# Two of six reloaded mixing matrices move to the row spectra's buffer, and are issued first

## The edit

`rowspec` (four banks of 512 elements) gives two further buffers of one set each, slots 10 and 11. Sets 0 and 1 of the last spectrum are loaded into them, as soon as both row turns of spectrum 3 are done. The loads of the last spectrum are then issued in the order of the table: 0, 1, 4, 5, 2, 3, where it was 4, 5, 0, 1, 2, 3. Sets 4 and 5 keep their buffers (those of sets 12 and 13), and sets 2 and 3 go to the buffers of sets 14 and 15, where they went to those of sets 8 and 9. The order of the mixing stays.

```diff
+        rowspec = sb("rowspec", [P, 4, BANK])
+        rbuf += [rowspec[:, 2 * i:2 * i + 2, :].rearrange("p s k -> p (s k)") for i in range(2)]
         rset = [t.rearrange("p (g w m) -> p g w m", g=4, w=2) for t in rbuf]
         stat = sb("stat", [P, 2, SETS, 4, 32])
-        rowspec = sb("rowspec", [P, 4, BANK])
...
                 elif at < SETS:
                     pool.wait_ge(main_full, UNITS + max(1, at))
+                elif slot >= RING + R_ALIAS:
+                    pool.wait_ge(rows_turned, 2 * 4)
                 else:
                     pool.wait_ge(main_full, 2 * UNITS)
                 nc.gpsimd.dma_start(rbuf[slot], ins["R"][at // SETS // 2, :, set_at(at)]).then_inc(r_in[slot], 16)
...
-            for at in range(4 * SETS):
-                if r_loaded(at):
-                    load_r(at)
+            for at in range(3 * SETS):
+                load_r(at)
+            for s in LAST_LOADS:
+                load_r(3 * SETS + LAST_ORDER.index(s))
...
-LAST_LOADS = {4: 2, 5: 3, 0: 4, 1: 5, 2: 8, 3: 9}
+LAST_LOADS = {0: RING + R_ALIAS, 1: RING + R_ALIAS + 1, 4: 2, 5: 3, 2: 4, 3: 5}
```

## The program it belongs to

```python
def _L3_conv_ref(x, R_real, R_imag, W, b):        # KX = KY = 32
    R = R_real + 1j * R_imag
    D = dct_matrix(nY)
    v = jnp.moveaxis(x, -1, -3)
    v = jnp.einsum('kn,bcxn->bcxk', D, v)
    v = jnp.fft.rfft(v, axis=-2, norm='ortho')
    vt = v[..., :KX, :KY]
    vt = jnp.einsum('ijab,ejab->eiab', R, vt)
    spec = jnp.zeros((B, dv, nXf, nY), dtype=vt.dtype).at[..., :KX, :KY].set(vt)
    u = jnp.fft.irfft(spec, n=nX, axis=-2, norm='ortho')
    u = jnp.einsum('kn,bcxk->bcxn', D, u)
    v_out = jnp.moveaxis(u, -3, -1)
    w = x @ W.T + b
    return jax.nn.relu(v_out + w)
...
x = x + _L2_conv_ref(_gn(x), L2_conv_R_real, L2_conv_R_imag, L2_conv_W, L2_conv_b)
x = x + _L3_conv_ref(_gn(x), L3_conv_R_real, L3_conv_R_imag, L3_conv_W, L3_conv_b)
```

## Baseline

| | |
|---|---|
| time, median of 3 runs (lowest to highest) | 422.98 us (422.1 to 425.39) |
| profiled execution, its own time | 423.32 us |
| its span, the slowest core (core 3) | 421.7 us |
| TensorE busy (matmuls), VectorE, ScalarE, GpSimd | 338.2, 265.4, 179.9, 82.5 us |
| DMA share and rate, core 3, 340 to 350 us | 0.24, 94 GB/s |
| the same, 365 to 370 us | 1.04, 369 GB/s |
| the same, 372.5 to 375 us | 1.02, 415 GB/s |
| granted clock, core 3, 372.5 to 375, 375 to 377.5, 377.5 to 380, 380 to 382.5, 382.5 to 385 us | 1.00, 0.51, 0.50, 0.62, 1.00 |

### Its profile

How to read it: one execution, slowest core, us unless ns; L and a number is a source line. 1 busy time by engine, 2 the same in 40 slices (tenths; PEclk the granted TensorE clock), 3 DMA queues, 4 the chain that set the end, 5 groups by cost and what they waited for, 6 DMA issues and landing times.

```text
span 421.7 us, 10121 instructions; the slowest of 8 cores (412.5 to 421.7 us)
## 1 busy us (share of the span) xinstructions
PE 338.2 (80%) x3688; PEld 204.4 (48%) x3688; DVE 265.4 (63%) x539; ACT 179.9 (43%) x360; POOL 82.5 (20%) x100
## 2 busy tenths in 40 slices
PE   0011004789899899999999999999999999979996
PEld 0011002445455455655556676656666655545453
DVE  2865696459997866566665437556346566754554
ACT  1009957249565636344464555546435512000000
POOL 9103830068621102321002022001100001100000
PEclk9999999999999999999999999999999999978999
DMA  7999998068803824976505449202700033872446
GB/s 196 321 328 328 299 317 243 7 187 242 248 28 70 269 77 122 304 232 217 175 1 133 171 146 260 97 2 65 239 2 3 1 133 132 266 297 87 176 195 243
DMA packets 20193, 72.27 MB, mean 171 GB/s; under 512 B 2736, under 2 KB 3376, under 8 KB 20144
## 3 DMA queue, kind: packets, MB, share of 16 engines
q0 software_dynamic: 10016, 41.16, 32.3%
q1 hardware_dynamic: 10128, 30.45, 21.5%
HBM read 55.49 MB, written 12.85 MB: 162 GB/s over the span
## 4 chain that ended last, share of the span: by engine, by line
PE 61%; DMA 14%; issue 9%; DVE 8%; POOL 4%; SPq 2%; ACT 1%; DVEq 1%; another core or an unknown queue 0%; POOLq 0%; ACTq 0%
PE main L497 15%; PE turned L549 11%; PE side L619 6%; DMA image<-in_x 5%; PE vps L561 5%; PE main L512 5%; PE main L463 4%; DMA conv_in<-in_R 4%; DMA ring<-in_x,start 3%; PE side L602 3%; PE side L595 3%; PE main L478 2%; POOL ring L368 2%; PE turned L497 2%; SPq L321 2%
## 5 line engine op out<-in xcount | busy, mean ns | idle before, releaser
L741 ACT ACTIVATE tout<-turned 112x512 f32<-112x512 f32 x112 | 60.8, 595 | 106.8 <-PE turned L549 104.0
L497 PE MATMUL main<-image,wnorm 128*128 128x448 f32 x184 | 79.2, 568 | 0.9 <-DVE image L1047 0.6
L549 PE MATMUL turned<-slate,image 128*112 128x128 f32 x448 | 61.2, 280 | 4.8 <-DVE image L1038 4.1
L398 POOL DMA_DIRECT2D ring<-in_R x44 | 23.8, 542 | 202.2 <-PE side L619 171.4
L701 ACT ACTIVATE junk<-image,nk 128x896 bf16<-128x896 f32 x56 | 58.1, 1041 | 2.9 <-DVE image L1041 2.8
L549 PEld LDWEIGHTS turned<-slate,image 128*112 128x112 f32 x448 | 48.2, 135 | 21.2 <-issue 20.8
L497 PEld LDWEIGHTS main<-image,wnorm 128*128 128x128 f32 x184 | 34.0, 195 | 35.3 <-issue 35.2
L1041 DVE SCALAR_TENSOR_TENSOR image<-main,image 128x896 f32<-128x896 f32 x28 | 30.0, 1086 | 18.5 <-PE main L512 15.6
L1038 DVE SCALAR_TENSOR_TENSOR image<-main,cbias,image 128x896 f32<-128x896 f32 x28 | 32.0, 1142 | 14.1 <-PE main L484 8.7
L561 PE MATMUL vps<-tout,slate 112*32 112x128 f32 x896 | 35.7, 276 | 0.1
L368 POOL DMA_INDIRECT ring<-in_x,start x19 | 23.5, 1237 | 59.5 <-DVE start L939 53.1
(11 more groups left out here) (185 smaller groups left out, 513.1 us busy)
## 6 DMA issues: line engine op xcount, KB each, us to landing
ring<-in_R POOLq DMA_DIRECT2D x44, 512.0 KB, 6.9
image<-in_x SPq DMA_DIRECT2D x28, 448.0 KB, 12.9
out<-image SPq DMA_DIRECT2D x26, 448.0 KB, 2.8
conv_in<-in_R POOLq DMA_DIRECT2D x10, 512.0 KB, 10.0
conv_in<-conv_in SPq DMA_DIRECT2D x20, 114.0 KB
shared<-shared SPq DMA_DIRECT2D x8, 114.0 KB
out<-image SPq DMA_DIRECT2D x4, 224.0 KB, 2.2
slate<-in_late SPq DMA_DIRECT2D x1, 660.0 KB, 7.8
```

The source lines that it names most:

```text
L398: nc.gpsimd.dma_start(rbuf[slot], ins["R"][at // SETS // 2, :, set_at(at)]).then_inc(r_in[slot], 16)
L497: nc.tensor.matmul(banks[:, h, 0:PAIR], wnorm[b][:], image[b][:, first:first + PAIR], start=True, stop=False, skip_group_check=True)
L549: last = nc.tensor.transpose(turned[0:HALF, h, P * l:P * (l + 1)], image[b][:, first:first + HALF], con["k_ident"])
L741: nc.scalar.activation(tout[u % TOUT][:, h, :], turned[0:HALF, h, :], ACT.Copy).then_inc(a_copied, 1)
```

## Forecast, written ahead of the run

TensorE was taken to bound the kernel, waiting for the last two matrices' loads; 2.89 us of wait plus 2.55 of slow clock less 0.2 of masking gave 5.2 us, span 416.5 us, kernel 418.2 us, range 416.2 to 420.8 us.

## Timing with the edit

Change in run time: -0.73%.

The changed kernel takes 420.64 us (median of 15 runs), the kernel before, timed beside it, 423.52 us (median of 15). The ratio is 0.9927, with a 95% interval of 0.9903 to 0.9952: 0.7% faster.

A forecast was written before the change was run, and what follows sets the result against it.

The forecast's parts named there:

- The wait of 2.89 us on the slowest core would go: Before the last two matrices on core 3, TensorE's load waits of 1.28 and 1.61 us, 2.89 us together, would vanish.
- the fourth load of the burst: In the kernel before, it was there when its matrix was used, about 371.6 us; the last load now takes that place.
- The slow clock of 2.55 us behind it would go: Behind the wait, eight matmuls at clock 0.50 took 5.82 us against 3.27 undisturbed; no fall was expected, 2.55 us gained.
- The masking on VectorE would give back 0.2 us: Masking behind the new last matrix starts late, at 373.29 us and some 2 us later; may return 0.2 us of gain.
- 1.7 us: What core 1 had to win from the change, bringing its span to 416.1 us.
- Nothing later takes the gain back: Wait and slow clock lie on the path that sets the end, and nothing after them takes them back.
- The slowest core would stay near 416.5 us: Core 3 at 416.5 us, core 1 at 416.1, core 2 at 415.9, core 6 at 415.7; kernel near 418.2 us.
- 5.2 us: Gain summed for core 3: 2.89 of wait plus 2.55 of slow clock, less 0.2 for masking; span 416.5 us.
- The forecast of slower by a burst of four that still comes 15 us late: If the fourth load lands about 15 us after issue, one wait hits the last matrix, slow clock reaches further; near 424.5 us.

## Looking back

### Why the prediction was nearly right on the mechanism, and took the gain for two thirds more than it was

The prediction was 418.2 us, 4.8 us below the 422.98 us of before, and held faster by over 1% for the likeliest (a chance of 0.57). The time measured, 420.64 us, lies in its range of 416.2 to 420.8 us, near the upper end, and the gain is under 1%, to which it had given 0.40.

**The main cause.** The kernel is 0.7% faster (420.64 against 423.52 us, ratio 0.9927 with an interval of 0.9903 to 0.9952), because two of the six reloads of the last spectrum now run before the others and no longer in one burst with them. TensorE waited 0.8 to 2.9 us for the last two matrices on all eight cores before, and on none after; the mixing of the last spectrum, from its first matmul to the first transform back, went from 22.3 to 27.6 us on the different cores to 22.0 us on all. When the same two loads, in the same buffers, were held back until the burst began, all else as changed, the waits were back on every core, 0.4 to 4.1 us, and the kernel took 421.85 us, with a ratio of 1.0016 (0.9974 to 1.0058) to the one before. With the early pair alone, the other loads in their old buffers, it took 419.66 us, ratio 0.9949 (0.9916 to 0.9983). With the six loads left out of the changed kernel it took 419.83 us, ratio 0.9940 (0.9890 to 0.9989): no more gain than with the early pair can be measured.

**The wait of 2.89 us on the slowest core would go.** Right. The prediction inferred it from the fourth load of the burst, which was there in time in the kernel before. The sets that use the last loads of the burst now run without a gap on all eight cores. HBM Reference in the Trainium skill, at the head of the page, says that the two cores of a domain share its bandwidth, about 358 GB/s for each when both stream. The trace of the kernel before agrees roughly: from 360 to 370 us, with all eight loading for most of it, the cores moved 304 to 372 GB/s each, and single stretches of 2.5 us reached 419 GB/s. Whether the sharing sets that rate, or the core's own DMA engines, busy for 0.95 to 1.01 of that time, no run here tells. The slowest load of the burst of six landed 12.8 to 15.1 us after its issue on the cores of two traces of the kernel before; with four loads in the burst it was 8.2 to 11.1 us on those of the changed kernel.

**The slow clock of 2.55 us behind it would go.** Right, and somewhat undersized. The granted clock of core 3 was 0.50 behind the two waits (1.2 GHz) and is 1.00 in that place after the change (2.4 GHz). Wait and slow clock together were worth more than their sum of 5.4 us: the mixing of the slowest core is 5.6 us shorter (27.6 against 22.0), and that is with a new wait of 0.6 us in it, so that they were worth 6.2 us. The slow clock also stretched the last 16 mixing matmuls, to 1.08 us from the 0.64 us that the 16 before them took. The section on the clock gate in TensorE: Matmul & The Clock Gate of the Trainium skill (What's actually happening) names just two levels, set by how busy the engine has been; the levels of 1.00 and 0.50 agree with that.

**The masking on VectorE would give back 0.2 us.** The right place, but a mis-sized term: TensorE now waits 0.60 to 0.63 us on every core for the last masked matrix. VectorE thus sets the 22.0 us of the mixing, and a wait for a load as short as that costs nothing: with all six loads in the burst one core waited 0.44 us and its mixing took 22.0 us all the same. On a core that waited without the slow clock there was less to win than its wait, 1.4 us where the prediction took off 1.7 us.

**Nothing later takes the gain back.** Missed, by some tenths of a microsecond. TensorE's work from the transform back to its last matmul is alike to 0.05 us in both kernels, but the last stores, of 224 KB, landed after 2.2 us on the slowest core before and after 2.9 us on the slowest after. The part from the transform back to the end grew there from 38.3 to 38.8 us.

**The slowest core would stay near 416.5 us.** This is the step that failed, and it made 4.8 us of a gain that was 2.9 us. (With the 1.6 us outside the span, 416.5 us is 418.1 us, which the prediction has as 418.2 us.) It took 5.2 us off the slowest core of one trace and compared what was left with the other seven spans of that trace, less their own waits. Within that trace this holds: with each core's mixing cut to 22.0 us the slowest would end at 416.4 us. But the starts of that trace (the time at which a core reaches the first mixing matmul of the last spectrum) are not those of the next run, and without waits the core that starts its mixing last, or nearly last, is the slowest. The latest start in the trace of before was 355.9 us; in the five traces of kernels in which no core waits for a load it was 356.2 to 358.2 us, and the slowest spans were 417.3 to 419.5 us. The 358.2 us stood in the kernel before with only its reloads left out, so late starts come without the change too.

In the first trace after the change the slowest core started at 357.6 us. The sum closes: the mixing gives 5.58 us, the later start takes 1.75 us, the longer rest, from the transform back to the end, 0.53 us, which leaves 3.3 us, and the spans went from 421.7 to 418.4 us. A second trace of the kernel before shows such a core waiting: it started at 356.7 us and ended at 420.1 us, 1.6 us behind the slowest, with 2.3 us of mixing beyond 22.0 us, so that it would have kept the slowest span at 417.8 us.

How much the slowest core gains is known less well than that. Its span was 421.4 us on average in the kernel before (24 runs), and 418.6 us in the changed kernel (12 runs of another series), 2.7 us less; the mean of all eight cores went from 417.5 to 415.5 us, 2.0 us less. On another chip the slowest span fell from 422.8 us (6 runs) to 418.3 us (4 runs), 4.6 us, and the mean of the cores by 3.1 us; those few runs, with a ratio of 0.9896 (0.9807 to 0.9984), would allow the predicted size. All series together, the kernel before (38 runs) and the four kernels in which no core waits for a load (39 runs), the slowest span fell by 3.2 us and the mean of the cores by 2.1 us. The mixing alone became 2.4 us shorter on the mean core, from 24.4 us in two traces to 22.0. So the mixing accounts for the gain of the average core, and the slowest gained more than that, but less than the 5.6 us of the first trace's slowest core. That the starts alone make the difference is argued from the traces, not shown by a run of its own.

**Did the change cost anything upstream?** Hardly. The kernel before with its six reloads left out, in its own buffers, took 419.70 us, and the changed kernel beside it 419.21 us (4 runs each). The mean start of the mixing was 354.1 and 354.4 us in the kernel before and 354.1 to 354.8 us in all traces with the moved buffer. A cost of a few tenths can't be told from the spread of the cores.

**The forecast of slower by a burst of four that still comes 15 us late** did not happen: with four loads in the burst the slowest landed after 11.1 us at most in two traces of the changed kernel. The longest landing, 17.1 us, came with all six in the burst.

### What to carry to other kernels

A load that TensorE waits for late in a burst can be helped by moving other loads out of the burst, into any buffer that falls free in a quiet stretch, even if the awaited load itself stays where it is. Where the time is that of the slowest of several cores, don't take a stall off the slowest core of one trace alone: build each core's span from a start, the disturbed stretch and the rest, and take the stall off all of them, in more than one trace. Expect less than the stall of the worst core and somewhat more than that of the average one: here the 5.6 us of the worst became a gain of 2.9 us, with 2.4 us on the average.

### What the runs showed of the hardware that was not expected

The fall of the clock does not follow the length of the wait. In each of the two traces of the kernel before, three of eight cores fell behind 2.6 to 2.9 us of waiting, in two pieces; two others waited 2.60 and 2.73 us and kept 3.27 us for the eight matmuls. With all six loads in the burst and the pair in the row spectra's buffer, two cores waited 4.10 and 4.12 us, and none of the eight fell. Between their two waits TensorE worked for 3.1 us; on the slowest core of the kernel before it was 0.7 us. What decides it was not tried.

The last four stores of a core landed after a median of 2.2 to 2.3 us on five of the six cores whose clock had fallen some 40 us earlier, and after 2.7 to 3.3 us on every other core of all eight traces. Why is open.
